# Attention and quantised product in one pipelined kernel: scaling moved to ScalarE, transposes and clips at other slots

### Which function is being tuned?

```python
# x: (16, 512, 128); attention has 16 heads of dimension 8 that share one k and one v
n = layernorm(x)
latent = n @ Wc_down                         # 64 wide
q = (latent @ Wq_up).reshape(16, 512, 16, 8)
k, v = split(latent @ Wkv_up, 8)
att = softmax(causal(q . k / sqrt(8)))
x1 = x + (att @ v).reshape(16, 512, 128) @ Wc_proj

scale = max(act_scale, 1e-5)
z = layernorm(x1) / scale
xq = clip(round(z), -127, 127)
out = x1 + (xq * scale) @ (ternary_weight - 1).T + bias
```

### What does the change do?

- The transposes `Ya` on TensorE stand in slot 7, not 8; VectorE's reciprocal `y_inv` of them at place 3 of slot 7 and the product `y_t`, which frees `aux_ps`, at place 0 of slot 8 (before: place 3 of slot 8, after both clips, and place 0 of slot 9, after `xq`).
- VectorE's clips stand at (8, 2) and (9, 0), the sum `xq` at (9, 2).
- `z` is computed by ScalarE with four activations after the exponentials of slot 6, not by GpSimd in slots 5 and 6. The rounding stays on GpSimd in slot 7.
- A split of the maxima has four steps on GpSimd instead of five: the last subtraction writes the bf16 part itself.

```diff
                 # TensorE
-                    if slot == 8 and b:
+                    if slot == 7 and b:
                         turn_products(it, it - 2, 0, "Ya")
...
                 # ScalarE, after the exponentials of the slot
+                    if slot == 6 and c:
+                        wait(act, z_rounded, it - 3)
+                        wait(act, ln2_step, (it - 2) * 5)
+                        for n in range(NT):
+                            act.activation(z[:, n, :], x1[:, n, :], ACT.Identity,
+                                           bias=ln2[:, 3, n:n + 1], scale=ln2[:, 4, n:n + 1]).then_inc(z_done, 1)
...
                 # VectorE
-                    if at == (8, 3) and c:
-                        wait(dve, z_step, (it - 2) * (NT + 1))
+                    if at == (7, 3) and b:
+                        invert(it, it - 2, 0, "Ya")
+                    if at == (8, 0) and b:
+                        normalise(it - 2, 0)
+                    if at == (8, 2) and c:
+                        wait(dve, z_rounded, it - 2)
                         dve.tensor_scalar(z_lo[:, :, :], z_up[:, :, :], ROUND + QB, ROUND - QB, ALU.min, ALU.max).then_inc(clipped, 1)
+                    if at == (9, 0) and c:
                         dve.tensor_scalar(z_hi[:, :, :], z_up[:, :, :], ROUND - QB, ROUND + QB, ALU.max, ALU.min).then_inc(clipped, 1)
-                    if at == (9, 0) and c:
+                    if at == (9, 2) and c:
                         wait(dve, clipped, (it - 2) * 2)
                         dve.scalar_tensor_tensor(out=xq[:, :, :].rearrange("p n c -> p (n c)"),
...
-                    if at == (8, 3) and b:
-                        invert(it, it - 2, 0, "Ya")
-                    if at == (9, 0) and b:
-                        normalise(it - 2, 0)
...
                 # GpSimd, split_maxima
-                pool.tensor_tensor(m_r[:, p, 1, :], m_r[:, p, 0, :], m_parts[:, p, 1, :], ALU.subtract).then_inc(m_split, 1)
-                wait(pool, m_split, at + 4)
-                apart(pool, it)
-                pool.tensor_scalar(m_parts[:, p, 2, :], m_r[:, p, 1, :], 1.0, 0.0, ALU.mult, ALU.add).then_inc(m_split, 1)
+                pool.tensor_tensor(m_parts[:, p, 2, :], m_r[:, p, :], m_parts[:, p, 1, :], ALU.subtract).then_inc(m_split, 1)
...
-            def scale_x1(tiles):
-                for n in tiles:
-                    pool.tensor_scalar(z[:, n, :], x1[:, n, :], ln2[:, 4, n:n + 1], ln2[:, 3, n:n + 1],
-                                       ALU.mult, ALU.add).then_inc(z_step, 1)
...
                     if slot == 5 and c:
                         normalise2(it - 3)
-                        scale_x1(range(0, 2))
-                    if slot == 6 and c:
-                        scale_x1(range(2, NT))
```

More of the change, by code:

```diff
@@ L160, in program @@
         neg_max = sb("neg_max", [128, 2, NTILE], F32)
-        m_r = sb("m_r", [128, 2, 2, NTILE], F32)
+        m_r = sb("m_r", [128, 2, NTILE], F32)
         m_parts = sb("m_parts", [128, 2, PARTS, NTILE], BF16)
@@ L222, in program @@
         ln2_step = sem("ln2_step")
-        z_step = sem("z_step")
+        z_done = sem("z_done")
+        z_rounded = sem("z_rounded")
         clipped = sem("clipped")
@@ L236, in program @@
         N_HOT = 2 * RING
-        N_SPLIT = 2 * PARTS - 1
+        N_SPLIT = PARTS + 1
         N_K = 2 + NPAIR // 2
@@ L781, in split_maxima @@
                 wait(pool, m_split, at + 1)
-                pool.tensor_tensor(m_r[:, p, 0, :], whole, m_parts[:, p, 0, :], ALU.subtract).then_inc(m_split, 1)
+                pool.tensor_tensor(m_r[:, p, :], whole, m_parts[:, p, 0, :], ALU.subtract).then_inc(m_split, 1)
                 wait(pool, m_split, at + 2)
                 apart(pool, it)
-                pool.tensor_scalar(m_parts[:, p, 1, :], m_r[:, p, 0, :], 1.0, 0.0, ALU.mult, ALU.add).then_inc(m_split, 1)
+                pool.tensor_scalar(m_parts[:, p, 1, :], m_r[:, p, :], 1.0, 0.0, ALU.mult, ALU.add).then_inc(m_split, 1)
                 wait(pool, m_split, at + 3)
-                pool.tensor_tensor(m_r[:, p, 1, :], m_r[:, p, 0, :], m_parts[:, p, 1, :], ALU.subtract).then_inc(m_split, 1)
-                wait(pool, m_split, at + 4)
-                apart(pool, it)
-                pool.tensor_scalar(m_parts[:, p, 2, :], m_r[:, p, 1, :], 1.0, 0.0, ALU.mult, ALU.add).then_inc(m_split, 1)
+                pool.tensor_tensor(m_parts[:, p, 2, :], m_r[:, p, :], m_parts[:, p, 1, :], ALU.subtract).then_inc(m_split, 1)
             def select_causal(b, unit):
@@ L809, in normalise2 @@
                 apart(pool, b)
-            def scale_x1(tiles):
-                for n in tiles:
-                    pool.tensor_scalar(z[:, n, :], x1[:, n, :], ln2[:, 4, n:n + 1], ln2[:, 3, n:n + 1],
-                                       ALU.mult, ALU.add).then_inc(z_step, 1)
             def round_z(b):
-                wait(pool, z_step, b * (NT + 1) + NT)
+                wait(pool, z_done, (b + 1) * NT)
                 apart(pool, b)
-                pool.tensor_scalar(z_up[:, :, :], z[:, :, :], 1.0, ROUND, ALU.mult, ALU.add).then_inc(z_step, 1)
+                pool.tensor_scalar(z_up[:, :, :], z[:, :, :], 1.0, ROUND, ALU.mult, ALU.add).then_inc(z_rounded, 1)
             def turn(it, ring):
```

### What did one profiled run look like?

One profiled execution on the slowest core, in us unless ns is written; L12 is line 12 of the kernel. 1 busy time (PEld: TensorE's weight loads), 2 busy tenths in 40 slices (PEclk: granted clock), 3 DMA queues, 4 the chain that ended last, 5 costly groups with the idle time before them and its releaser, 6 DMA issues.

```text
span 755.5 us, 16140 instructions
## 1 busy us (share of the span) xinstructions
PE 619.9 (82%) x4808; PEld 332.1 (44%) x4808; DVE 514.6 (68%) x1245; ACT 436.4 (58%) x830; POOL 504.7 (67%) x753
## 2 busy tenths in 40 slices
PE   1378989897986979798697979889798979898862
PEld 1134445454543545445254545545454545554421
DVE  2176768687765877776586778678787867787432
ACT  2113676575664757576465757656666647665750
POOL 8331757678594676849557695858777775867672
PEclk9985999898997999999799999989999989999995
DMA  7322122214040131404013040402212120300000
GB/s 161 92 65 58 44 76 52 71 26 110 17 118 19 33 87 25 111 16 118 19 27 93 23 113 16 119 17 70 64 43 77 38 83 16 104 17 16 16 20 23
DMA packets 82377, 43.70 MB, mean 58 GB/s; under 512 B 29136, under 2 KB 82192, under 8 KB 82192
## 3 DMA queue, kind: packets, MB, share of 16 engines
q1 hardware_dynamic: 81216, 42.34, 21.4%
q10 hardware_dynamic: 1072, 0.27, 0.2%
HBM read 8.66 MB, written 4.19 MB: 17 GB/s over the span
## 4 chain that ended last, share of the span: by engine, by line
PE 45%; POOL 17%; issue 12%; DVE 10%; ACT 8%; SPq 5%; DMA 2%; POOLq 1%; DVEq 0%; ACTq 0%
PE pv_ps L391 14%; PE max_ps L416 11%; POOL probs L799 7%; PE score_ps L369 6%; ACT probs L527 5%; PE score_ps L372 2%; SPq L281 2%; DVE z_hi L679 2%; POOL ln L765 2%; PE aux_ps L400 2%; ACT y_raw L532 2%; PE aux_ps L451 2%; PE aux_ps L462 2%; DVE neg_max L607 2%; DVE xq L682 2%
## 5 line engine op out<-in xcount | busy, mean ns | idle before, releaser
L607 DVE TENSOR_REDUCE neg_max<-max_ps 128x1 f32<-128x352 f32 (+15 forms) x768 | 376.8, 525 | 183.1 <-PE max_ps L416 179.8
L527 ACT ACTIVATE probs<-score_ps 128x512 f32<-128x512 f32 x640 | 348.6, 603 | 170.0 <-PE score_ps L369 129.3
L799 POOL TENSOR_SCALAR_AFFINE_SELECT probs<-probs 128x512 f32<-128x512 f32 x256 | 285.0, 1126 | 175.0 <-ACT probs L527 175.0
L416 PE MATMUL max_ps<-k_max,q_rows 104*128 104x32 bf16 (+15 forms) x1024 | 249.3, 310 | 20.3 <-DVE neg_max L607 12.7
L391 PE MATMUL pv_ps<-probs,v_ones 128*32 128x512 f32 (+3 forms) x2048 | 189.2, 467 | 34.2 <-POOL probs L799 22.3
L416 PEld LDWEIGHTS max_ps<-k_max,q_rows 104*128 104x128 bf16 x1024 | 124.2, 149 | 144.6 <-DVE neg_max L607 66.2
L369 PE MATMUL score_ps<-q_rows,k_rows 107*128 107x512 bf16 x256 | 93.1, 407 | 5.0 <-DMA q_rows<-m_parts 5.0
L391 PEld LDWEIGHTS pv_ps<-probs,v_ones 128*32 128x32 f32 x2048 | 49.0, 112 | 107.9 <-issue 65.4
L372 PE MATMUL score_ps<-q_rows,k_rows 107*128 107x384 bf16 x256 | 80.1, 336 | 0.5 <-ACT probs L527 0.5
L373 PE MATMUL score_ps<-q_rows,k_rows 107*128 107x128 bf16 x256 | 56.6, 221 | 0.0
L458 PE MATMUL aux_ps<-ident,xn 128*128 128x128 f32 x64 | 13.5, 347 | 42.1 <-DVE y_t L619 29.0
(11 more groups left out here) (87 smaller groups left out, 582.2 us busy)
## 6 DMA issues: line engine op xcount, KB each, us to landing
q_rows<-q SPq DMA_DIRECT2D x144, 128.0 KB
xa<-in_L_attn_x_dram SPq DMA_DIRECT2D x16, 256.0 KB, 4.8
xr<-in_L_attn_x_dram SPq DMA_DIRECT2D x16, 256.0 KB, 5.1
out_dram<-o_sb SPq DMA_DIRECT2D x16, 256.0 KB, 2.3
k_max<-kf SPq DMA_DIRECT2D x16, 144.0 KB
k_max<-kf SPq DMA_DIRECT2D x16, 108.0 KB
q_rows<-one_hot SPq DMA_DIRECT2D x3, 512.0 KB, 6.7
q_rows<-m_parts SPq DMA_DIRECT2D x96, 8.0 KB, 2.4
```

The costliest lines, as they stand in the source:

```text
L416: s = pe.matmul(max_ps[:, k % 3, n * width:n * width + width], half[:, i:8 * T:NTILE], k_max[ring][0:K_MAX, n64, PAIR * second:PAIR * seco ...
L527: act.activation(probs[kind][:, 512 * n:512 * n + 512], score_ps[:, (ring + chunk) % 3], ACT.Exp, scale=SCALE).then_inc(exp_done, 1)
L607: dve.tensor_reduce(neg_max[:, p, tiles[0]:tiles[0] + n], src, AX_X, ALU.max, negate=True).then_inc(max_done, 1)
L799: pool.affine_select(out=v, in_=v, compare_op=ALU.is_ge, fill=0.0, base=0, pattern=[[0, 4], [1, TQ], [TQ, 8]], channel_multiplier=-1).then ...
```

### How long did it take before?

| | |
|---|---|
| time, median of 3 runs | 759.38 us (759.33 to 760.5) |
| profiled execution: time, span | 757.22 us, 755.5 us |
| PE (TensorE) busy | 619.9 us, 82% |
| DVE (VectorE) busy | 514.6 us, 68% |
| ACT (ScalarE) busy | 436.4 us, 58% |
| POOL (GpSimd) busy | 504.7 us, 67% |
| mean granted TensorE clock | 0.929 of full speed |

### Faster or slower?

New time over old: 0.9311, so faster.

The changed kernel takes 704.7 us (701.92 to 707.09) against 759.36 us before: a ratio of 0.9311, 95% interval 0.9263 to 0.9358.

The account below looks back on a forecast made before the run. The prediction took TensorE's stream, busy 82% of the span, to set the pace. 29 us less 10, less a few us for a later `xq` wait or lower clock, gave 16 us less: 743 us, range 732 to 757.

Parts of the forecast that it names:

- The first step: TensorE's transposes of `xn` wait for `y_t` to free `aux_ps`; nearly all of that 29.0 us was to go.
- The second step: ScalarE's slot 7 exponentials start near 2.9 us later, eating all the mask gain and costing 0.6 us per turn, 10 us.
- the clock's sign: On TensorE, a lower granted clock or a later wait on `xq` was to take a few us off the gain.
- The way to the other side: Late exponentials delay scores and masks 2.9 us each turn, 46 us against 29 + 14 won: about 763 us; slower: 0.09.

### Why was the prediction wrong?

**The main cause.** The kernel got 54 us faster because stops of TensorE fell away, above all its wait for `y_t`, and because many of the stops had cost twice: their own length, and a stretch at half clock that began in them or just behind. Of the 54.1 us of the profiled spans, 32.6 us are idle time (135.6 to 103.0 us) and 21.5 us are busy time of the same 4808 matmuls (619.9 to 598.4 us), at a mean granted clock of 0.966 instead of 0.929. Apart from start and end, the clock stood at half for 68 us before and for 14 us after. That the clock's part is real and hangs on the stops was shown by filling one of them: eight matmuls per turn whose result nobody reads, put into the kernel before ahead of its wait for `y_t`, made it 14 us faster (745.2 us) though nothing was taken away; the original matmuls ran about 20 us shorter.

**The first step, that the wait on `y_t` goes and brings nearly all of its 29.0 us, was right.** All 29.0 us went, though they had stood in twelve turns, 2.4 us on average, and not spread over 16 at 1.8. With the early transposes, reciprocal and `y_t` alone the kernel took 720.3 us, 39 us less. What was not seen is that the change cures this stop twice: with `z` on ScalarE, the clips apart and the shorter split, but the transposes put back, only 2.1 us of the wait returned, and the kernel took 720.55 us. The parts therefore do not add up: the early transposes alone give 39 us, the rest alone 39 us, both 54.7 us.

**The second step charged 10 us for exponentials that start 2.9 us later: right in mechanism, too large in size.** The prediction held that ScalarE, waiting for `ln2` and then making `z`, would eat all of the gain at the mask and cost 0.6 us per turn on top. ScalarE did wait for `ln2` (56.4 us in all) and start the exponentials of slot 7 late, so that the scores wait 19.9 us for them. But the wait on the mask fell by 19.6 us, from 22.3 to 2.7. One took the place of the other with a balance of 0.3 us, and nothing of the 10 us shows. Moving `z` alone was even worth 14 us (745.14 us, with runs from 741 to 752): the first clip then fell into a pause of GpSimd (418 instead of 1202 ns), the wait on `y_t` shrank to 23.0 us, and in the profiled run the clock was 0.951.

**The step that failed most is the clock's sign.** The forecast subtracted "a few us for a later wait on `xq` or a lower granted clock", 3 us in its sum. The clock went up and gave 21.5 us. The trace of before had it: the window of 364 to 368 us ran at a clock of 0.50 behind a 2.88 us wait on `y_t`, and sixteen products in it took 1.94 us where they take 1.07 us at full clock. The 68 us at half clock in that trace put a bound on it: half of them, 34 us, is an estimate of the most that the clock could give back. With 29 us of waits removed, nothing charged for the exponentials and the measured 21.5 us of clock the sum is 51 us of the 54.7; that part could be bounded before the run, but its size came from the measurement.

**The way to the other side** (late exponentials that hold up everything by 2.9 us a turn, about 763 us) did not come: TensorE stopped 1.43 us for them in a typical turn, near the place where it had stood about 2 us for the mask.

**What stays open.** Between the kernel after and the one with the transposes put back, TensorE's idle time is the same (103.0 us in both; 105.7 and 105.6 us in a second pair), and yet they are 16 us apart, all of it busy time of the same matmuls. TensorE's order alone accounts for 10.0 us (709.76 us with only VectorE's reciprocal and `y_t` put back, against 719.8 us with the transposes back too). In slot 7 the four transposes stand directly behind TensorE's stop on the exponentials, and there the clock fell in or behind 1 of 13 such stops; with the transposes put back it fell in 7 of 12. Why is not settled: two filler matmuls in that place, in the kernel with the transposes put back, left the time at 720.21 us and the falls at 7 of 13. Two parts were not tried by themselves: the split in four steps instead of five, and the clips apart.

### What carries over to other kernels?

Before you price a stop of TensorE, look at the granted clock in the windows behind it: where it drops to half, the matmuls that follow cost nearly twice (1.94 instead of 1.07 us here), and the removal of the stop can give that back as well. Not every stop does it, so the time that a trace spends at half clock gives a bound and not a forecast. In an in-order engine, look for what a released product stands behind; moving it ahead of long operations that nobody awaits, or moving those apart, can cure the same stop, and doing both does not bring the sum. When a wait moves from one engine to another in the same stretch, take the difference of the two, not the new one on top.

### What did the runs show of the hardware?

- Stops shorter than 3 us brought half clock, but not each of them: in the 2.88 us from 360.1 us of the trace of before the clock fell, in and after the 2.86 us from 408.7 us it did not. It did so for six of twelve waits on `y_t`.
- Matmuls whose result nobody reads, put into a wait, paid off: 120 of them took 28.3 us of TensorE and the kernel became 14 us faster (759.15 to 745.2 us).
- A VectorE clip of 128x512 f32 between SBUF tiles took 0.42 us while GpSimd paused and 0.90 to 1.30 us, two to three times that, beside its masks. The rows of before, VectorE and then GpSimd:

```profile
407.05 1.20 DVE L678 TENSOR_SCALAR z_lo<-z_up 128x512 f32<-128x512 f32 x1
408.18 1.30 DVE L679 TENSOR_SCALAR z_hi<-z_up 128x512 f32<-128x512 f32 x1
...
406.88 2.31 POOL L799 TENSOR_SCALAR_AFFINE_SELECT probs<-probs 128x512 f32<-128x512 f32 x2
```

Both clips lie beside the two masks that run from 406.88 to 409.19 us. In the kernel after, `z_lo` ran from 374.08 to 374.50 us, in GpSimd's pause up to 374.86, and took 0.42 us; `z_hi` from 375.33 us, beside a mask, took 0.90. The Trainium skill, "SBUF — State Buffer", section "Who interferes with whom", says that VectorE's two-port modes and GpSimd take a shared port pair by turns, each for a whole instruction, and that the second to come waits. These rows agree with it.
